# Early weight loads, a re-ordered output pipeline and two-operand norms in the second layer of a two-layer AdaLN transformer kernel

**Profiler page.** The page is one execution under the profiler, slowest core; times in us unless marked ns, Lnnn a source line. Parts: engine busy times, 40 slices in busy tenths (PEclk is TensorE's granted clock), DMA queues, the critical chain, the costliest instruction groups (busy, mean ns, idle before and its releaser), DMA issues. The chain is left out here.

```text
span 2224.1 us, 44404 instructions
## 1 busy us (share of the span) xinstructions
PE 2052.4 (92%) x16332; PEld 894.7 (40%) x16332; DVE 1726.9 (78%) x3942; ACT 1527.9 (69%) x3121; POOL 697.2 (31%) x1258
## 2 busy tenths in 40 slices
PE   6799999999999999999999999999999969889884
PEld 5233333333333333333333333333333238746563
DVE  3888888888888888888888888888888517724664
ACT  2068787878787787878787878787868835424553
POOL 2213141414233232313132323141411104402666
PEclk9599999999999999999999999999999979989997
DMA  5230403031212212121213040403110030100111
GB/s 150 39 70 7 72 11 68 18 61 29 50 36 43 48 32 51 28 51 33 55 25 69 10 72 7 73 14 65 19 30 2 1 106 33 43 24 6 52 39 33
DMA packets 138228, 93.08 MB, mean 42 GB/s; under 512 B 90784, under 2 KB 127776, under 8 KB 138016
## 3 DMA queue, kind: packets, MB, share of 16 engines
q1 hardware_dynamic: 138016, 90.30, 19.9%
HBM read 31.00 MB, written 20.97 MB: 23 GB/s over the span
## 5 line engine op out<-in xcount | busy, mean ns | idle before, releaser
L755 ACT ACTIVATE probs<-b_bank 128x512 f32<-128x512 f32 (+1 forms) x2304 | 1172.3, 578 | 347.5 <-PE b_bank L915 336.6
L632 DVE TENSOR_REDUCE m_part<-a_bank 128x1 f32<-128x512 f32 (+3 forms) x2048 | 1190.4, 634 | 153.7 <-PE a_bank L885 111.0
L915 PE MATMUL b_bank<-q_pack,k_pack 34*128 34x512 bf16 (+7 forms) x5120 | 921.2, 347 | 3.9 <-DMA q_pack<-m_rows 2.3
L885 PE MATMUL a_bank<-k_pack,q_pack 64*128 64x512 bf16 (+3 forms) x2560 | 810.9, 357 | 54.7 <-DVE m_part L632 31.1
L957 PE MATMUL acc<-probs,v_tile 128*32 128x512 f32 (+3 forms) x5120 | 587.4, 540 | 3.1 <-POOL probs L498 0.8
L915 PEld LDWEIGHTS b_bank<-q_pack,k_pack 64*128 64x128 bf16 (+1 forms) x5120 | 309.8, 94 | 510.9 <-ACT probs L755 435.7
L885 PEld LDWEIGHTS a_bank<-k_pack,q_pack 64*128 64x128 bf16 x2560 | 226.0, 94 | 344.8 <-DVE m_part L632 211.4
L498 POOL TENSOR_SCALAR_AFFINE_SELECT probs<-probs 128x512 f32<-128x512 f32 (+1 forms) x192 | 151.7, 790 | 609.2 <-ACT probs L755 609.1
L629 DVE CUSTOM_DVE_ANT_0 a_bank<-a_bank,mask_a 128x128 f32<-128x128 f32 (+3 forms) x512 | 241.8, 512 | 66.8 <-PE a_bank L885 66.8
L957 PEld LDWEIGHTS acc<-probs,v_tile 128*32 128x32 f32 x5120 | 107.9, 108 | 175.7 <-issue 118.5
L513 POOL TENSOR_TENSOR o_w<-o_rl,signs 128x16 f32<-128x16 f32 x64 | 14.7, 230 | 413.9 <-DVE o_rl L655 413.9
(11 more groups left out here) (197 smaller groups left out, 1789.7 us busy)
## 6 DMA issues: line engine op xcount, KB each, us to landing
q_pack<-part SPq DMA_DIRECT2D x384, 64.0 KB, 2.3
k_pack<-part SPq DMA_DIRECT2D x192, 64.0 KB, 2.3
headT<-scratch SPq DMA_DIRECT2D x80, 128.0 KB, 4.0
scratch<-qkvT SPq DMA_DIRECT2D x16, 512.0 KB, 2.8
xg<-in_L_attn_x SPq DMA_DIRECT2D x16, 256.0 KB, 2.7
scratch<-qkvT SPq DMA_DIRECT2D x32, 128.0 KB, 2.7
q_pack<-m_rows SPq DMA_DIRECT2D x256, 2.0 KB
x<-in_L_attn_x SPq DMA_DIRECT2D x4, 1024.0 KB, 11.6
```

The costliest lines, as they stand in the source:

```text
L632: dve.tensor_reduce(out, bank[:, 0:w], AX.X, ALU.max).then_inc(a_maxed, 1)
L755: act.activation(probs[:, n % P_RING, h, at:C], b_bank[bank_no(("B", n, h))][:, at:C], ACT.Exp, scale=HD ** -0.5) \
L885: ins = pe.matmul(a_bank[at % A_RING][:, 0:w], q_pack[buf][rows, hp, 0, q:q + P], k_pack[buf][rows, 0, C * c:C * c + w], start=True, stop= ...
L915: ins = pe.matmul(b_bank[bank_no(slot)][:, at:at + C - q], k_pack[par][rows, n2, P * kt:P * (kt + 1)], q_pack[par][rows, h // 2, n2, C * j ...
```

**Old kernel.**

| what | value |
|---|---|
| median of 3 runs | 2224.24 us (2223.81 to 2225.34) |
| the profiled execution | 2225.9 us, span 2224.1 us |
| PE busy, whole span | 2052.4 us (92%) |
| granted TensorE clock from 1800 to 1801 us, 1801 to 1802, 1802 to 1803 | 1.00, 0.55, 0.50 |
| granted clock from 1825 to 1830 us, 1830 to 1840 | 0.66, 1.00 |
| busy from 2050 to 2100 us | PE 42.14, DVE 33.45, ACT 29.03, POOL 32.73 us |
| busy from 2200 to 2224 us | PE 4.39, DVE 8.45, ACT 4.63, POOL 14.61 us |
| second layer, L1638 on ACT, scale and shift of 256 columns | 0.59 us each, 2 per norm and unit |
| second layer, L1697 on POOL, row product of 512 columns | 1.34 us each, 1 per unit |
| second layer, L1577 on DVE, row addition of 512 columns | 1.04 us each, 1 per unit |
| second layer, L1568 on DVE, two-operand form, 256 columns from PSUM | 0.48 us each, 2 per unit |
| load of x in the middle stage | 4 issues of 1024 KB, 11.6 us from issue to landing |

**Reference program.**

```python
# x: 2 x 2048 x 256, float32
for layer in (0, 1):
    sa, ca, ga, sb, cb, gb = modulation(c, wmod)        # rows of 256, one per batch
    h = layernorm(x) * (1 + ca) + sa
    x = x + ga * attention(h)          # layer 1: causal, one head, inner size 128
    h = layernorm(x) * (1 + cb) + sb
    x = x + gb * ffn(h)                # layer 1: ffn(h) is used as layernorm(h) * ln_g + ln_b
```

**Change tried.** Three things are changed together. The middle stage's weights are loaded by the attention's last group into tiles that the attention has finished with (`wqkv`, `qkvT`), so those loads stand ahead of the stage's start. In the second layer the steps of odd units come one slot later, the last unit's product with the values goes to a bank of its own (`score_banks`) and stands ahead of the projection of the unit before; ACT's copies of turned exponentials stand ahead of its norm steps; the ring of x tiles has 7 places for 6. And the norms listed in `DIRECT` (the first norm of all 16 units, the second of the last two) are applied on DVE alone: (x - mean) * row, then times the deviation plus the row or tile, two `scalar_tensor_tensor` for each half of the unit in each step. For them ACT's scale and shift, POOL's row product and two of its four small steps fall away.

```diff
                 par, more = g % 2, g + 2 < GROUPS
+                if g == GROUPS - 1:
+                    sp.wait_ge(rows_ready, WPARTS * GROUPS)
+                    sp.wait_ge(rows_out, 48 * GROUPS)
+                    load_weights(sp)
                 if more:
...
         def _(sp):
-            sp.dma_start(wp[:, :, :], Wproj.rearrange("(k p) n -> p k n", p=P)).then_inc(w_loaded, 16)
-            sp.dma_start(f_in[:, :, :], fW.rearrange("(k p) n -> p k n", p=P)).then_inc(w_loaded, 16)
-            sp.dma_start(fv_in[:, :, :], fV.rearrange("(k p) n -> p k n", p=P)).then_inc(w_loaded, 16)
-            sp.dma_start(fc_in[:, :, :], fC.rearrange("(k p) n -> p k n", p=P)).then_inc(w_loaded, 16)
-            sp.dma_start(wq_in[:, :, :], w_qkv.rearrange("(k p) n -> p k n", p=P)).then_inc(w_loaded, 16)
-            sp.dma_start(wo_in[:, :, :], w_out.rearrange("(k p) n -> p k n", p=P)).then_inc(w_loaded, 16)
-            for k, v in enumerate((fb, b_out, ln_g, ln_b)):
-                sp.dma_start(rows_in[:, k, :], v.rearrange("(o n) -> o n", o=1).broadcast_to([P, D])).then_inc(w_loaded, 16)
             for b in range(B):
...
         NU = len(UNITS_1)
-        X_RING = 6
+        X_RING = 7
         H_RING = 4
+        DIRECT = (list(range(NU)), list(range(NU - 2, NU)))
         qkT = sb("qkT", [P, B, 2, S])
...
-        def second_task(r):
-            return 4 * (r // 2) + r % 2 + 2
+        def counted_from(r):
+            return 4 * (r // 2) + 2 * (r % 2) + 2
         def due(v, lag):
-            return [r for r in range(NU) if second_task(r) + lag == v]
+            return [r for r in range(NU) if counted_from(r) + lag == v]
+        def product_bank(r):
+            return score_banks[:, 0:C] if r == NU - 1 else out_bank[:, :]
...
                 pe.wait_ge(taken, before[max(low, high) + 1])
-                if r:
+                if r == NU - 1:
+                    pe.wait_ge(exped, N)
+                elif r:
                     pe.wait_ge(x3_made, 2 * r)
                 for kt in range(t + 1):
-                    pe.matmul(out_bank[:, 0:2 * P], v1[:, b, kt, :], pT(r)[:, kt, :], start=kt == 0, stop=False)
-                pe.matmul(out_bank[:, P:2 * P], v1[:, b, t + 1, :], pT(r)[:, t + 1, P:2 * P], start=False, stop=True) \
+                    pe.matmul(product_bank(r)[:, 0:2 * P], v1[:, b, kt, :], pT(r)[:, kt, :], start=kt == 0, stop=False)
+                pe.matmul(product_bank(r)[:, P:2 * P], v1[:, b, t + 1, :], pT(r)[:, t + 1, P:2 * P], start=False, stop=True) \
                     .then_inc(multiplied, 1)
...
                 for k in range(2):
-                    ins = pe.matmul(out_bank[:, D * k:D * (k + 1)], aoT[:, r % 2, P * k:P * (k + 1)], woT[:, b, :], start=True, stop=True)
+                    ins = pe.matmul(product_bank(r)[:, D * k:D * (k + 1)], aoT[:, r % 2, P * k:P * (k + 1)], woT[:, b, :], start=True, stop=True)
                 ins.then_inc(projected, 1)
...
                 for r in due(u, 2):
+                    if r == NU - 2:
+                        multiply(NU - 1)
                     project(r)
                 if u < N:
                     for g in range(2, chunks[u]):
                         turn(u, g)
                 for r in due(u, 1):
-                    multiply(r)
+                    if r < NU - 1:
+                        multiply(r)
                 for n in LATER.get(u, ()):
...
                 for k in range(2):
-                    dve.scalar_tensor_tensor(out=xr[:, r % X_RING, k, :], in0=out_bank[:, D * k:D * (k + 1)], scalar=rl[:, r, k:k + 1],
+                    dve.scalar_tensor_tensor(out=xr[:, r % X_RING, k, :], in0=product_bank(r)[:, D * k:D * (k + 1)], scalar=rl[:, r, k:k + 1],
                                              in1=xr[:, r % X_RING, k, :], op0=ALU.mult, op1=ALU.add).then_inc(x3_made, 1)
                 moments(0, r, xr[:, r % X_RING, :, :], x3_made, 2 * r + 2)
+                if r in DIRECT[0]:
+                    weigh(0, r, xr[:, r % X_RING, :, :], rowmod[:, 4, TASKS[UNITS_1[r][0]][0], :])
+            def weigh(which, r, src, row):
+                dve.wait_ge(ln_done[which], 2 * r + 2)
+                for k in range(2):
+                    ins = dve.scalar_tensor_tensor(out=hr[:, r % H_RING, k, :], in0=src[:, k, :], scalar=mv[:, which, r % 2, k, 0:1],
+                                                   in1=row, op0=ALU.subtract, op1=ALU.mult)
+                ins.then_inc(weighed[which], 1)
             def add_shift(r):
                 h = hr[:, r % H_RING, :, :]
                 b = TASKS[UNITS_1[r][0]][0]
-                dve.wait_ge(hs_made, r + 1)
-                dve.tensor_tensor(h, h, rowmod[:, 3, b, :].unsqueeze(1).broadcast_to([P, 2, D]), ALU.add).then_inc(h2_made, 1)
+                if r in DIRECT[0]:
+                    dve.wait_ge(weighed[0], DIRECT[0].index(r) + 1)
+                    dve.wait_ge(shift_made[0], r + 1)
+                    for k in range(2):
+                        ins = dve.scalar_tensor_tensor(out=h[:, k, :], in0=h[:, k, :], scalar=rs[:, 0, r % 2, k:k + 1],
+                                                       in1=rowmod[:, 3, b, :], op0=ALU.mult, op1=ALU.add)
+                    ins.then_inc(h2_made, 1)
+                else:
+                    dve.wait_ge(hs_made, r + 1)
+                    dve.tensor_tensor(h, h, rowmod[:, 3, b, :].unsqueeze(1).broadcast_to([P, 2, D]), ALU.add).then_inc(h2_made, 1)
                 moments(1, r, h, h2_made, r + 1)
+                if r in DIRECT[1]:
+                    weigh(1, r, h, last_rows[:, 1, b, :])
             def add_branch(r):
+                dve.wait_ge(x3b_made, r + 1)
+                if r in DIRECT[1]:
+                    dve.wait_ge(weighed[1], DIRECT[1].index(r) + 1)
+                    dve.wait_ge(shift_made[1], r + 1)
+                    for k in range(2):
+                        ins = dve.scalar_tensor_tensor(out=xr[:, r % X_RING, k, :], in0=hr[:, r % H_RING, k, :],
+                                                       scalar=rs[:, 1, r % 2, k:k + 1], in1=xr[:, r % X_RING, k, :], op0=ALU.mult, op1=ALU.add)
+                    ins.then_inc(res_made, 1)
+                    return
                 dve.wait_ge(yg_made, r + 1)
-                dve.wait_ge(x3b_made, r + 1)
                 dve.tensor_tensor(xr[:, r % X_RING, :, :], xr[:, r % X_RING, :, :], hr[:, r % H_RING, :, :], ALU.add) \
...
                     add_attention(r)
-                for r in due(u, 4):
+                for r in due(u, 5):
                     add_shift(r)
-                for r in due(u, 6):
+                for r in due(u, 7):
                     add_branch(r)
...
                     act.wait_ge(projected, r - 1)
-                act.activation(aoT[:, r % 2, :], out_bank[:, 0:2 * P], ACT.Copy).then_inc(ao_taken, 1)
+                act.activation(aoT[:, r % 2, :], product_bank(r)[:, 0:2 * P], ACT.Copy).then_inc(ao_taken, 1)
...
                     exponential(u + 1)
-                for r in due(u, 3):
-                    if r >= H_RING:
-                        act.wait_ge(res_made, r - H_RING + 1)
-                    centre(0, r, hr[:, r % H_RING, :, :], xr[:, r % X_RING, :, :], hn_made)
-                for r in due(u, 5):
-                    centre(1, r, hr[:, r % H_RING, :, :], hr[:, r % H_RING, :, :], yn_made)
                 if u < N:
                     for g in range(1, chunks[u]):
                         take(u, g)
+                for r in due(u, 3):
+                    if r not in DIRECT[0]:
+                        if r >= H_RING:
+                            act.wait_ge(res_made, r - H_RING + 1)
+                        centre(0, r, hr[:, r % H_RING, :, :], xr[:, r % X_RING, :, :], hn_made)
+                for r in due(u, 6):
+                    if r not in DIRECT[1]:
+                        centre(1, r, hr[:, r % H_RING, :, :], hr[:, r % H_RING, :, :], yn_made)
                 for r in due(u, 1):
...
+            def steps(which, r):
+                return sum(1 if n in DIRECT[which] else 3 for n in range(r))
             def deviation(which, r):
                 i = r % 2
                 pool.wait_ge(ln_done[which], 2 * r + 2)
-                if r >= 2:
+                if r >= 2 and r - 2 in DIRECT[which]:
+                    pool.wait_ge((h2_made, res_made)[which], r - 1)
+                elif r >= 2:
                     pool.wait_ge((hn_made, yn_made)[which], r - 1)
-                pool.tensor_tensor(ve[:, which, :], mv[:, which, i, :, 1], eps[:, :], ALU.add).then_inc(dev_step[which], 1)
-                pool.tensor_tensor(minus[:, which, :], zero[:, :], mv[:, which, i, :, 0], ALU.subtract).then_inc(dev_step[which], 1)
-                pool.wait_ge(dev_step[which], 3 * r + 2)
-                pool.tensor_tensor(rs[:, which, i, :], ve[:, which, :], half[:, :], ALU.pow).then_inc(dev_step[which], 1)
-                pool.wait_ge(dev_step[which], 3 * r + 3)
```

(75 more changed lines are left out.)

**After the run.** The kernel now needs 1.6% less time.

The changed kernel takes 2189.55 us (median of 4 runs, 2188.44 to 2190.80) against 2224.79 us before in the same comparison (2223.81 to 2226.60): 35.2 us less, a ratio of 0.9841 with a 95% interval from 0.9824 to 0.9858. Its profiled execution took 2190.24 us with a span of 2188.4 us.

A forecast was written before the change was run, and what follows sets the result against it. PE's order of work was taken to set the time in the first two stretches, the tail of two units in the third. Gains of 13, 9 and 6.5 us, together 28.5, gave 2196 us, range 2187 to 2206.

The forecast's parts named there:

- 0.6 us per unit: Second layer: work that DVE was expected to gain per unit from the change, about 0.6 us.
- The early weights: Start of the middle stage: weights already there at 1800 us and a shorter idle stretch of PE, sum 13 us.
- nothing but the landing of the loads: Start of the middle stage: nothing computes until the last weight row lands; early weights move the set-up forward by 10.9 us.
- the 4 MB of x: Middle stage: x, issued at 1800 us too, should land before its first use, near 1821 instead of 1831.75 us.
- The part of it on the clock: Set-up of the middle stage: ran at half the granted clock after PE's idle stretch; perhaps 2 us more come back.
- The second layer: Second layer, 2050 to 2190 us: PE's waits for ACT's copies and DVE's addition to x shrink, sum 9 us.
- most of PE's wait for ACT's copies would go: Second layer: copies no longer stand behind a norm step waiting for POOL; most of 11.7 us goes.
- little of the wait for DVE's addition would go: Second layer: little of PE's 9.5 us wait goes, as DVE's maxima still stand ahead of the addition to x.
- The end: Tail of two units: last product free of the addition before it, POOL products off the chain; 2214.5 instead of 2221, 6.5 us.
- the count of DVE's work there: At the end: about 2.8 us of DVE work for each of two additions and two shifts, then 0.9 us.
- The feared way to the other side: DVE's in-order norms, waiting for POOL, delay maxima 2 us per unit, 32 us over 16, ending near 2228; slower overall 0.02.

**Why the prediction held in the sum and missed in two of its terms.**

The forecast was 2196 us with a range from 2187 to 2206; 2189.55 was measured. The sum of gains, 28.5 us forecast against about 35 measured, hides one term forecast at less than half of what it brought and one that hardly came. That the total fell into the range is in part luck: the two misses have opposite signs.

**The main cause.** The largest part of the 35.2 us is 22.5 us between two products of the second layer with the values, the first and that of unit 14, the last but one (184.8 us before, 162.3 after). There the waits of PE fell from 30.0 to 9.9 us. Two waits of in-order engines shrank. One stood between units: the odd unit's product with the values came so soon after the even unit's that it waited for DVE to add the even unit to x and free the PSUM bank (11.1 us over the stretch, 4.2 after). The other went through ACT: copies that PE waits for stood behind a norm step that waited for POOL (17.5 us, 4.1 after). Both can be seen in the timeline of the kernel before:

```profile
2124.96 0.88 DVE L1568 SCALAR_TENSOR_TENSOR xr<-out_bank,rl,xr 128x256 f32<-128x256 f32 x2
2125.98 2.40 PE L1502 MATMUL out_bank<-attn 128*128 128x256 f32 x10 [1.53 <-DVE xr L1568]
...
2136.51 1.09 ACT L1638 ACTIVATE hr<-xr,shift,rs 128x256 f32<-128x256 f32 x2 [2.40 <-POOL shift L1692]
2137.51 0.74 ACT L1624 ACTIVATE x<-turn_bank 128x512 f32<-128x512 f32 x2
2138.23 0.63 PE L1491 MATMUL turn_bank<-ident,p 128*128 128x128 f32 x4 [2.72 <-ACT x L1624]
```

Runs that each kept a part of the change show what it is worth. All contain the early weight loads. All but the first also apply the second norm of the last two units on DVE, and hold 7 tiles of x; all but the first and the third give the last unit's product its own bank. "New order of ACT and POOL" stands for ACT's copies ahead of its norm steps together with POOL's powers ahead of its row products and the second norm one slot later.

| what is changed in the second layer | time, us | first product to that of unit 14, us | PE's wait for the bank (DVE's addition), us | unit 14's product to the end, us |
|---|---|---|---|---|
| nothing (weights only) | 2212.2 | 184.8 | 11.1 | 31.9 |
| new order of ACT and POOL | 2200.2 | 172.9 | 12.0 | 33.2 |
| first norm on DVE | 2197.4 | 169.3 | 11.2 | 33.2 |
| odd units one slot later | 2193.3 | 163.7 | 1.2 | 35.0 |
| norm on DVE and new order | 2196.4 | 169.5 | 11.1 | 31.8 |
| odd units later and new order | 2184.1 | 158.7 | 1.5 | 30.4 |
| all three (the change) | 2189.6 | 162.3 | 4.2 | 31.7 |

The one-slot shift of the odd units is the largest single cure: adding it to norm and new order brings 6.8 us, adding it to the new order alone 16.1 us, and alone it takes the stretch from 184.8 to 163.7 us. The norm on DVE and the new order cure the same wait for ACT's copies: either alone shortens the stretch (to 169.3 and 172.9 us), and both together do no more than the norm alone (169.5 us). With the odd units moved, the kernel without the norm on DVE is the faster one: 2184.1 us for 2189.6, the fastest of all.

Three things stay open. The new order was run only as a whole, so it is not shown which part of it cures the wait. How long ACT waits for POOL does not tell what PE loses: over the stretch it was 18.3 us with the weights alone, 18.3 with the norm on DVE and 24.1 with the odd units moved, while PE waited 17.5, 4.6 and 8.4 us for the copies; why the shift alone halves PE's part was not isolated. And the seventh tile of x had no run of its own; no engine is seen waiting for a load of x in this stretch before the change.

**What the norm on DVE costs.** Of the 5.5 us between 2184.1 and 2189.6, the profiles put 1.0 us ahead of the first product, where both kernels do the same work, 3.6 us in the stretch, and 1.3 us behind it. So 3.6 us is the part that can be put down to DVE's extra work, and 2.7 us of it is PE's wait for the addition to x (4.2 for 1.5 us). The norm's two-operand operations take DVE 26.7 us more than the row additions that they replace, 1.7 us per unit, and from 2115 us on DVE is busy 93% of the time. The prediction had said 0.6 us per unit. That term was mis-sized: four operations at the 0.48 us that one with a PSUM operand takes, less a row addition of 1.04 us, would have been 0.9 us already, and the operations of the second step (scale and shift) took 0.93 us each in the mean, while those of the first step took 0.50. The trace shows when: a pair of the second step took 0.87 us at 2176.38 us, where no row operation of POOL ran beside it until its last 0.3 us, and 2.00 us at 2090.28 us, as one row operation of POOL ended (2090.37) and the next, of 1.26 us, began (timeline of the changed kernel).

```profile
2090.28 2.00 DVE L1590 SCALAR_TENSOR_TENSOR hr<-hr,rs,rowmod 128x256 f32<-128x256 f32 x2
2090.33 1.26 POOL L1709 TENSOR_TENSOR xr<-xr,last_rows 128x512 f32<-128x512 f32 x1
...
2176.38 0.87 DVE L1590 SCALAR_TENSOR_TENSOR hr<-hr,rs,rowmod 128x256 f32<-128x256 f32 x2
```

The extra 1.13 us is nearly POOL's whole instruction. The Trainium skill, "SBUF — State Buffer", section "SBUF: two separate sides", says that a DVE operation with two SBUF inputs and a GpSimd operation that reads SBUF hold one shared pair of ports in turn and the later one fully blocks. By that rule, the trace agrees.

So the price belongs to the schedule and not to the operation. With the norm on DVE, the new order, and only the odd units in their old slots, the same operations took 0.48 us each over the stretch, while DVE's last additions to x took 1.13 us each for 0.66 in the changed kernel. With the norm back on ACT and POOL those additions took 1.50 us each.

**The early weights: 13 us forecast, 12.6 measured alone.** With only the early loads added to the kernel before, it took 2212.2 us for 2224.9. The step was right that nothing but the landing of the loads held the set-up of the middle stage, worth 10.9 us, and the 4 MB of x landed in time. The part of it on the clock was not borne out: 2 us were hoped for from a warmer TensorE, but the set-up ran at the 1.2 GHz level again (granted clock 0.50 from 1800 to 1810 us), and from DVE's first gate to the first addition to x it took 20.1 us for 20.9 before, 0.8 us less. So 11.8 us are accounted for at that addition. That the whole came so near 13 is partly luck: the first product of the second layer stands between 1992.8 and 1994.6 us in the seven kernels that do the same work up to it.

**The second layer: 9 us forecast, 22.5 measured.** The prediction said that most of PE's wait for ACT's copies would go, and it did. It said that little of the wait for DVE's addition would go, because DVE's maxima still stand ahead of it. That step failed: it looked only at the order within DVE's slot and not at PE's, where the odd unit's product now comes a slot later. This wait fell from 11.1 to 4.2 us, and to 1.2 us where the odd units' slot alone was changed. It also summed waits from 2050 to 2190 us alone (11.7 and 9.5 us) where the stretch holds 17.5 and 11.1, and left out that PE, waiting less, keeps the 2.4 GHz level: its busy time for the same 749 matmuls fell by 3.2 us.

**The end: 6.5 us forecast, 0.5 measured.** The last product did come free of the addition before it, and its projection was done at 2167.67 us. The failed step is the count of DVE's work there: two additions and two shifts of the last two units at 2.8 us each and a last addition of 0.9, 12.1 us. From the start of DVE's addition of unit 14 to the end of its last operation (2166.94 to 2185.26 us) it was 18.3 us. The prediction left out the shift of unit 13 with its moments (2.9 us) and the last additions of units 12 and 13 (0.7 each), had half of the last operations (1.7 us for 0.9), and had unit 15's shift 1.0 us too short, a pair that took 1.87 us beside POOL's row product: 6.1 us in all. Between the two additions to x at 2166.94 and 2173.41 us, 6.5 us apart, DVE also had the shift of unit 13 and the last addition of unit 12. The chain moved from PE and POOL to DVE's order at the same length: 32.2 us before, 31.7 after. The last but one product also ran at a granted clock of 0.71 and took 5.81 us; with the norm back on ACT and POOL it ran at 1.00 and took 4.08, and that end took 30.4 us.

**The feared way to the other side.** It was that DVE, working both norm applications in order, would delay the maxima by 2 us per unit, 32 us in all. The direction exists, the size does not: 3.6 us in the stretch, at most 5.5 us in the whole kernel, against the kernel with the other two parts alone.

**What to carry to other kernels.**

When engines that work in order wait for one another, list every cure for a wait before adding them up: here two of three were cures for the same wait, and the one that added work to the engine which became the fullest made the kernel slower once the cheaper ones were in (2189.6 for 2184.1 us). A shift of steps by one slot adds no work, so try it first and price it from the producer's and the consumer's order alike; look at the end too, which was the longest, 35.0 us, where only the shift was made. At the end of a pipeline, count on each engine also the steps of the units before the last two.

**What the runs showed of the hardware that was not expected.**

- Two two-operand operations of DVE on 128x256 float32 in SBUF took 0.87 us with hardly any of a POOL row operation beside them and 2.00 us beside one of 1.26 us. Over the 32 single operations the mean was 0.93 us; with the odd units one slot earlier, and nothing else changed, it was 0.48 us over 24 of them.
- It goes the other way too: the POOL row operation that began at 2176.99 us, while such a DVE pair was running, took 1.39 us for 1.26.
- PE's work ended at nearly the same time before and after (1796.9 and 1796.8 us), but its granted clock was still 1.00 from 1800 to 1801 us before, and already 0.50 from 1799 to 1800 after, with the same work behind it. PE's first work came at 1810.90 us and at 1799.89, and both set-ups ran at 0.50. With the first norm back on ACT and POOL, PE's work ended at 1796.9 us and began again at 1800.03; the clock was 1.00 until 1801 us and 0.50 from then on.
